# Layer 1's context scaling and projection moved to the end of a slot, maxima's transposition moved ahead of the context products, context load moved to GpSimd's queue

### Which function is being tuned?

```python
xn = layernorm(x)                                    # x: (4, 1024, 256)
# layer 1 (names with 0 in the kernel)
qkv = (xn @ W_qkv + b_qkv).reshape(B, S, 16, 48)
scores = einsum('bshd,bsgd->bshg', q, k) / 4         # between the heads of one token
context = einsum('bshg,bsgd->bshd', softmax(scores), v)
attn = context.reshape(B, S, 256) @ W_out + b_out
# beside it a feed-forward of a binary tree of depth 8
gate = sigmoid((xn @ Wq.T) @ routers.T)              # 255 nodes
ffn = (leaf_probs(gate) @ leaf_values) @ Wout_w.T + Wout_b
x = x + attn + ffn
# layer 2: causal attention (16 heads) and a mixture of 8 experts (top 2) and a shared part
xn = layernorm(x)
x = x + causal_attention(xn) + moe(xn)
```

### What was edited?

It moves the events of a slot. `ctx0` and `clow0` go from the first half to right before `out0`; `negT0`, the transposition of the maxima and ScalarE's copy of them, goes from the slot's end to right before `pv0`; `tree0` on GpSimd goes from behind `stats1` to behind `vg0`. The load of the stored context is issued by GpSimd's queue in place of SyncE's, at the same place of the slot and behind the same two waits.

```diff
--- before.py
+++ after.py
@@ -145,26 +145,26 @@
     of("neg0", i)
     of("exp0", i - 1, True)
     order += [("norm0", 0, j) for j in tiles] * even
-    of("ctx0", i - 2)
     of("leafT0", i - 1)
     of("llow0", i - 1)
     order += [("qk0", 0, u) for u in sides] * odd
-    of("clow0", i - 2)
     if i + 1 >= TB - CH:
         of("stack0", i + 1)
     of("vg0", i + 1)
+    of("tree0", i + 1)
     of("turn1", i - 3)
     order += [("turn0", 0, j) for j in tiles] * even
+    of("negT0", i)
     of("pv0", i - 1)
     if CH <= i < TB - 2 * CH:
         of("stack0", i + CH)
     order += [("split0", 0, u) for u in sides] * odd + [("low0", 0, j) for j in tiles] * even
     of("low1", i - 3)
+    of("ctx0", i - 2)
+    of("clow0", i - 2)
     of("out0", i - 2)
     of("add0", i - 2)
-    of("negT0", i)
     of("stats1", i - 2)
-    of("tree0", i + 1)
     of("cload0", i - 1)
     return order
 
@@ -586,12 +586,6 @@
                         sp.wait_ge(s["folds_read"], 1)
                         for to in range(CH, 2 * CH):
                             copy_rows(to, s["rows_copied2"])
-                elif kind == "cload0":
-                    sp.wait_ge(c0_stored[n % 2], Q4 * 16 * (n // 2 + 1))
-                    if n >= 1:
-                        sp.wait_ge(s["cxlow_ready"], n)
-                    sp.dma_start(cS.rearrange("p c q t -> p (c q) t"),
-                                 scr_c0[n].rearrange("c q d h t -> (d h) (c q) t")).then_inc(c0_loaded[n % 2], 16)
                 elif kind == "wload0":
                     for dst, src in ((wout_s, w_out), (w1_s, w_kqv), (wo_s, w_o), (rw_s[:, :, :], router_w)):
                         sp.dma_start(dst, wv(src)).then_inc(s["w_loaded"], 16)
@@ -704,6 +698,12 @@
                     G.dma_start(scr_v0[n % 2, :, :, :, 0:DK].rearrange("g t c d -> (t c) g d"), Vt[n % 2]).then_inc(v0_stored[n % 2], 16)
                 elif kind == "tree0":
                     grow_tree(n)
+                elif kind == "cload0":
+                    pool.wait_ge(c0_stored[n % 2], Q4 * 16 * (n // 2 + 1))
+                    if n >= 1:
+                        pool.wait_ge(s["cxlow_ready"], n)
+                    G.dma_start(cS.rearrange("p c q t -> p (c q) t"),
+                                 scr_c0[n].rearrange("c q d h t -> (d h) (c q) t")).then_inc(c0_loaded[n % 2], 16)
                 elif kind == "vload0":
                     pool.wait_ge(v0_stored[n % 2], 16 * (n // 2 + 1))
                     if n >= 2:
```

### What does the profiler show before the change?

One profiled execution on the slowest core, in us unless ns is written; L12 is line 12 of the kernel. 1 busy time (PEld: TensorE's weight loads), 2 busy tenths in 40 slices (PEclk: granted clock), 3 DMA queues, 4 the chain that ended last, 5 costly groups with the idle time before them and its releaser, 6 DMA issues.

```text
span 375.5 us, 6134 instructions; the slowest of 8 cores (366.4 to 375.5 us)
## 1 busy us (share of the span) xinstructions
PE 302.3 (81%) x2228; PEld 229.7 (61%) x2228; DVE 224.0 (60%) x466; ACT 171.8 (46%) x322; POOL 130.6 (35%) x223
## 2 busy tenths in 40 slices
PE   1557596338966496999999999999988989898994
PEld 0556595328966495878887888966664444443353
DVE  3457447316746755185478679669775767775023
ACT  3333254405744353044555357434234657576660
POOL 7010766004474756536356743334450000000000
PEclk9958588857988987599999999999999999999898
DMA  8658979986673959205154325992005800000001
GB/s 133 124 100 174 171 129 246 251 175 122 125 108 66 202 108 198 50 4 160 23 148 119 113 85 155 176 269 91 0 0 106 166 2 3 0 2 0 2 2 56
DMA packets 64767, 39.08 MB, mean 104 GB/s; under 512 B 41653, under 2 KB 59706, under 8 KB 64354
## 3 DMA queue, kind: packets, MB, share of 16 engines
q1 hardware_dynamic: 61186, 31.84, 39.2%
q0 software_dynamic: 1248, 3.18, 4.5%
q10 hardware_dynamic: 2304, 3.67, 3.7%
HBM read 29.32 MB, written 9.22 MB: 103 GB/s over the span
## 4 chain that ended last, share of the span: by engine, by line
PE 57%; DMA 10%; DVE 10%; SPq 9%; issue 6%; ACT 5%; ACTq 1%
PE PS L1132 31%; PE PS L1331 5%; DMA scr_qk<-piece 5%; PE PS L1294 4%; PE PS L1318 4%; SPq L562 3%; DMA piece<-scr_c 3%; DVE nmp L915 3%; SPq L532 3%; PE PS L1209 2%; DMA piece<-in_w_qkv 2%; DVE piece L743 2%; PE PS L1190 1%; ACTq L1028 1%; PE PS L1218 1%
## 5 line engine op out<-in xcount | busy, mean ns | idle before, releaser
L1132 PE MATMUL PS<-xb,piece 128*128 128x512 f32 (+1 forms) x336 | 81.6, 392 | 2.9 <-DVE xb L743 2.9
L915 DVE TENSOR_REDUCE nmp<-PS 128x1 f32<-128x512 f32 (+1 forms) x96 | 53.5, 597 | 26.1 <-PE PS L1297 23.8
L1132 PEld LDWEIGHTS PS<-xb,piece 128*128 128x128 f32 x336 | 60.1, 210 | 13.3 <-DVE xb L743 3.7
L1112 ACT ACTIVATE piece<-PS 128x1024 f32<-128x1024 f32 (+3 forms) x64 | 42.3, 705 | 19.3 <-PE PS L1321 10.9
L1132 PE MATMUL PS<-piece,piece 128*128 128x512 f32 (+1 forms) x216 | 48.6, 374 | 0.0
L1132 PEld LDWEIGHTS PS<-piece,piece 128*128 128x128 f32 x216 | 38.1, 216 | 4.8
L730 POOL TENSOR_TENSOR piece<-piece,piece 128x512 fp32r<-128x512 f32 x20 | 28.8, 1440 | 30.5 <-ACT piece L1078 30.5
L1294 PE MATMUL PS<-piece,piece 103*128 103x512 bf16 (+1 forms) x96 | 31.0, 348 | 1.8 <-DVE nmp L915 1.5
L743 DVE TENSOR_TENSOR piece<-piece,piece 128x128 fp32r<-128x128 f32 (+3 forms) x26 | 23.4, 927 | 13.6 <-ACT piece L1051 7.7
L1318 PE MATMUL PS<-piece,piece 103*128 103x512 bf16 (+3 forms) x128 | 29.6, 307 | 1.6 <-ACT piece L1084 0.9
L726 POOL TENSOR_TENSOR piece<-piece,piece 128x512 f32<-128x512 f32 x16 | 21.0, 1314 | 25.5 <-DVE piece L890 25.5
(11 more groups left out here) (152 smaller groups left out, 557.7 us busy)
## 6 DMA issues: line engine op xcount, KB each, us to landing
scr_qk<-piece SPq DMA_DIRECT2D x8, 384.0 KB, 9.4
piece<-scr_qk SPq DMA_DIRECT2D x16, 192.0 KB, 4.6
piece<-in_w_gate SPq DMA_DIRECT2D x10, 256.0 KB, 3.2
piece<-in_w_up SPq DMA_DIRECT2D x10, 256.0 KB, 3.3
piece<-in_w_down SPq DMA_DIRECT2D x10, 256.0 KB, 4.6
piece<-scr_qk SPq DMA_DIRECT2D x16, 128.0 KB, 4.6
piece<-scr_v POOLq DMA_DIRECT2D x8, 256.0 KB, 3.4
piece<-scr_cmb ACTq DMA_DIRECT2D x8, 256.0 KB, 3.7
```

Source lines behind the costliest of these rows:

```text
L915: V.tensor_reduce(nmp[:, hh, i, part:part + 1], PS[:, BANK[event], 0:a_width(i, part)], AX.X, ALU.max).then_inc(s["a_maxed"], 1)
L1112: A.activation(PT[n % 2][:, 2 * p:2 * p + 2, 0:w], PS[:, 2 * p:2 * p + 2, 0:w], ACT.Exp, scale=SCALE).then_inc(s["p_ready"], 1)
L1132: last = M.matmul(to, left(a, k), right(z, k), start=start and n == 0, stop=stop and n + 1 == len(passes))
```

### How fast was the old version?

| | |
|---|---|
| time, median of 3 runs | 373.58 us (373.37 to 373.83) |
| profiled execution | 377.27 us, span 375.5 us on the slowest core (366.4 to 375.5 us) |
| TensorE matmul busy | 302.3 us (81%) |
| VectorE busy | 224.0 us (60%) |
| ScalarE busy | 171.8 us (46%) |
| GpSimd busy | 130.6 us (35%) |

### What was expected?

The prediction took TensorE's waits for the output projection's operand in layer 1's lone attention slots as what counts; gains and losses by slot summed to a loss of 1 to 2 us, giving 374.8 us, range 368.5 to 379.5.

### Did it help?

Change in run time: +5.0%.

The kernel after took 392.3 us (median of 4 runs: 391.69 to 392.48 us, and one at 408.81 us in which half of the cores ran slower at a lower clock and which the ratio leaves out), against 373.48 us for the kernel before in the same rounds: a ratio of 1.0498, 95% interval 1.0478 to 1.0519, a loss of 18.8 us. Its profiled run took 392.48 us with a span of 390.7 us on the slowest core. The profiled run of before was 3.8 us above its median, so that the slowest cores of the two traces show 15.2 us of the 18.8. The mean span of the eight cores went from 370.9 to 389.0 us, which is 18.1 us.

The account below looks back on a forecast made before the run.

Parts of the forecast that it names:

- The direction and the mechanism in the slots that run alone: Layer 1's lone attention slots: cast behind eviction and store issue, TensorE waits 4.8 us per slot; slower, chance 0.45.
- the waits for the context's load: Lone slots: VectorE's 5.58 us wait on the context's DRAM round trip should go, given a whole slot more.
- the copy of the maxima: Lone slots: put ahead of ScalarE's four stores, it removes the 3.47 us wait before the exponentials' scores.
- The step that failed: Later slots beside the experts: TensorE is full there and the shift passes through, with no loss counted.
- The sum of the lone slots: Third gains about 3 us, fourth loses 5 to 6.5, fifth gains 1.8, sixth stays, seventh loses 0.5: loss 1 to 2.
- The other side of the prediction: Slowest cores: store issue under 2 us, each slot gains 1 to 2 us, kernel 368 us; faster by over 0.2%: 0.42.

### Why was the prediction wrong?

**The main cause.** The change put ScalarE's cast of the scaled context behind the eviction of the next context and the issue of its four stores, and the output projection needs that cast. With nothing changed but the cast put first on ScalarE, the kernel took 374.52 us (0.9933 of before) where the changed one took 392.3 us (1.0498). The move of the scaling alone, on the kernel before, took 393.77 us (1.0512). The changed kernel with the whole scaling ahead of the context products took 368.91 us (0.9841).

**The direction and the mechanism in the slots that run alone were right.** The prediction said slower, though with a chance of only 0.45, by ScalarE's eviction and stores: 4.8 us of waiting ahead of each projection. The slowest core's trace shows 4.51, 7.25, 4.36, 4.55 and 4.25 us from the third slot to the seventh. Also right was that the waits for the context's load (VectorE's 5.58 us) and for the copy of the maxima (3.47 us) go.

**The step that failed** was the last one: that later slots run beside the experts, where TensorE is full, so that the shift passes through. From the seventh slot's projection to the end the kernel before took 229.5 us and the one after 239.5: 10.0 us, where the prediction had none (as a mean of the eight cores 227.8 and 238.1 us). A full TensorE was a fact of the old order, not of that stage. TensorE takes its work in order, and the expert matmuls that stand between the context products and the projection (2.98 us in one slot) didn't cover ScalarE's eviction and stores. So three projections waited there, 2.38 + 2.52 + 0.41 = 5.3 us. The granted clock in the two 10 us stretches with the long waits was 0.83, where it was 1.00 before, because it fell to 0.50 for a while after each wait, with TensorE busy; that is 2 x 10 x 0.17 = 3.4 us of full clock. Together that is 8.7 of the 10.0 us; the rest stays open. With the whole scaling ahead of the products, this part took 229.7 us.

**The sum of the lone slots was too small.** On the slowest cores, forecast against measured: the third slot, the first with a projection, was to gain 3 us, and its projection started 4.4 us earlier (85.60 to 81.20 us). From there on a slot goes from one projection to the next. The fourth was to lose 5 to 6.5, measured 20.99 - 13.72 = 7.3. The fifth was to gain 1.8, measured 17.18 - 16.31 = 0.9. The sixth was to stay, measured 16.50 - 15.11 = 1.4 lost. The seventh was to lose 0.5, measured 16.19 - 14.40 = 1.8. That makes 5.2 us where 1 to 2 were forecast.

The eight cores together show more, and where the sum went wrong. The forecast took the old waits from the slowest core, where they were long: 7.35 us in the third slot and 4.88 in the sixth, against 5.72 and 3.77 as a mean of the eight cores. The new waits vary less from core to core. So the mean core gained only 1.1 us in the third slot, lost 6.7 in the fourth, gained 2.0 in the fifth, and lost 1.9 and 2.3 in the sixth and seventh: a loss of 7.8 us, which with the 10.3 us beside the experts makes the 18.1 us of the mean span. Of the fourth slot's wait the issue of the stores is the smaller part: with the stores moved to SyncE's queue 4.86 of the 7.25 us stayed, as VectorE splits queries and keys ahead of the scaling there.

**A term was left out.** In the sixth slot the wait ahead of the projection is even shorter than before (4.55 against 4.88), and the slot still grew. Moving GpSimd's tree forward let the expert weights' subtraction start beside VectorE's normalization, which took 3.08 us beside it and 0.40 us in the slot without it. So the context products, which now stand behind the transposition of the normalized tile and behind that of the maxima, came 1.2 us later. Another 0.6 us is the fifth slot's projection, which ran at a lower clock: 0.55 + 2.76 us for its matmuls after the wait, against 0.36 + 2.18. The collision itself isn't new, as the same subtraction had stretched the scaling of the context to 3.56 us in the kernel before. All that the rest of the change adds to a slot is less than that: from the fifth slot to the seventh a slot took 16.2 us as a mean of the eight cores, and 15.8 us with the scaling moved alone and all else in its old place.

The Trainium skill, "SBUF — State Buffer", section "Who interferes with whom", says that VectorE in a two-port mode, which a tensor_scalar can enter, and GpSimd hold their shared port pair for a whole instruction, and that the other then blocks fully. The trace agrees in its times: in the fifth slot the normalization, which is a tensor_scalar, ended at 112.02 us, 0.16 us after GpSimd's subtraction. This collision isn't the main cause: with the tree back in its old place on the changed kernel it vanished, and the kernel took 398.46 us (1.0549 of before); the context's load then left GpSimd's queue 6 us later, and VectorE waited for it again.

**The other side of the prediction** (368 us, by a shorter issue of the stores) wasn't the way to it. From the third slot on the issue fell to 1.7 to 1.9 us in all lone slots but the fourth, and the waits stayed over 4 us. The time of 368.91 us came with the scaling ahead of the context products, which takes the cast out from behind the stores.

### What carries over to other kernels?

Giving a DMA round trip more slack by moving its consumer is sound, but the consumer's place on every engine's queue must be read again: list what now stands ahead of it, issues of DMAs included, and put it ahead of work whose result isn't needed soon. Here the same change is 0.7% faster than before with only the cast put first, 1.6% faster with the whole scaling ahead of the products, and 5% slower with the cast last. Read the old waits from all cores before they go into a sum: those of the slowest core were up to 1.6 us longer than the mean. Don't take a stage for full because its busy share was full under the old order: count what matmuls stand between the producer and the consumer, and add what a new wait costs in clock.

### What did the runs show of the hardware?

- Issuing four DMAs of 48 KB held ScalarE's queue for 1.7 to 1.9 us in most slots of the kernel after, and for 4.23 us in the fourth, whose first 1.35 us overlap SyncE's issue of two larger ones (3.55 us). With the stores moved to SyncE's queue the kernel took 380.16 us, a gain of 3.5% of the time before. The Trainium skill, "DMA: Bandwidth & Descriptors", section "Issuing engines are not separate DMA queues", says that issuing from several engines saves only the issue time, which is usually small relative to the DMA itself; here it stood ahead of the projection in the slots that run alone, and moving it was worth 13 us. What lengthens the issue wasn't isolated: in the fourth slot it took 3.7 to 4.2 us in five kernels where it overlapped SyncE's, and 1.5 and 2.9 us in two where it hardly did or didn't.
- Waits of 2.4 and 2.5 us in an otherwise full stretch came with a granted clock of 0.83 over 10 us, where it had been 1.00: the clock stayed at full speed (2.4 GHz) through the wait and then fell to half (1.2 GHz) for a stretch of work, which cost 3.4 us of full clock in the two places together. Behind the wait of 0.41 us it stayed at 1.00.
- VectorE's normalization of 128x256, 0.40 us alone, took 3.08 to 4.67 us when it met a GpSimd subtraction of 3.44 to 3.50 us, and ended 0.16 to 0.17 us behind it. Those over 4 us had started 0.5 to 1.1 us ahead of the subtraction, so starting first didn't spare them.
